# First attention: Q, K and V projected from fp16 pairs in place of rounded fp32 pairs

## What was changed

The two parts of the normed input and of the weights of Q, K and V become fp16 tiles. The weights are multiplied by 64 before they are split, and whoever reads the projections from PSUM multiplies by 1/64. GpSimd gets one more instruction per head for the scaled copy (512 columns for an even, 1024 for an odd period), and the same once in the norm phase; the rest of the change is the type of tiles, a scale on the ScalarE copies, and a three-operand form on VectorE.

```diff
@@ class Beside: gpsimd
+        for to, w, factor in self.scales:
+            self.nc.gpsimd.tensor_scalar(to, w, factor, None, ALU.mult).then_inc(self.is_scaled, 1)
+        if self.scales:
+            pool.wait_ge(self.is_scaled, len(self.scales))
@@ class Attention0Weights
-        self.qk_hi = [m.sb(f"wqk_hi{i}", [P, KC, 2, P], F32R) for i in range(2)]
-        self.qk_lo = [m.sb(f"wqk_lo{i}", [P, KC, 2, P], F32R) for i in range(2)]
-        self.v_hi, self.v_lo = m.sb("wv_hi", [P, KC, 2 * P], F32R), m.sb("wv_lo", [P, KC, 2 * P], F32R)
+        self.qk_hi = [m.sb(f"wqk_hi{i}", [P, KC, 2, P], F16) for i in range(2)]
+        self.qk_lo = [m.sb(f"wqk_lo{i}", [P, KC, 2, P], F16) for i in range(2)]
+        self.v_hi, self.v_lo = m.sb("wv_hi", [P, KC, 2 * P], F16), m.sb("wv_lo", [P, KC, 2 * P], F16)
+        self.scaled = m.sb("scaled", [P, 1024])
@@ attention0_phase, gpsimd, SPLIT
                     nc.gpsimd.tensor_tensor(wo_gated[:], w[:, -D:], gate64[:], ALU.mult).then_inc(gated, 1)
+                    wide = 1024 if parity else 512
+                    nc.gpsimd.tensor_scalar(scaled[:, 0:wide], w[:, 0:wide], W_SCALE, None, ALU.mult).then_inc(w_scaled, 1)
+                    pool.wait_ge(w_scaled, n + 1)
                     pool.wait_ge(w_hi_ready[parity], (2 + parity) * (i + j + 1 - parity))
-                    nc.gpsimd.tensor_tensor(wqk_lo[parity][:].rearrange("p k c n -> p (k c n)"), w[:, 0:512],
-                                            f32(wqk_hi[parity][:]).rearrange("p k c n -> p (k c n)"), ALU.subtract)
+                    nc.gpsimd.tensor_tensor(wqk_lo[parity][:].rearrange("p k c n -> p (k c n)"), scaled[:, 0:512],
+                                            wqk_hi[parity][:].rearrange("p k c n -> p (k c n)"), ALU.subtract)
...
@@ scalar, SPLIT
-                    nc.scalar.activation(wqk_hi[parity][:].rearrange("p k c n -> p (k c n)"), w[:, 0:512], ACT.Copy).then_inc(w_hi_ready[parity], 1)
+                    nc.scalar.activation(wqk_hi[parity][:].rearrange("p k c n -> p (k c n)"), w[:, 0:512], ACT.Copy,
+                                         scale=W_SCALE).then_inc(w_hi_ready[parity], 1)
...
@@ scalar, QK (V alike)
-                    nc.scalar.activation(out, ps_aux[:, n % AB], ACT.Copy).then_inc(aux_hi, 1)
+                    nc.scalar.activation(out, ps_aux[:, n % AB], ACT.Copy, scale=1.0 / W_SCALE).then_inc(aux_hi, 1)
@@ vector, QK (V alike)
-                    nc.vector.tensor_tensor(lo[:, h % 2, tok], ps_aux[:, n % AB], hi[:, h % 2, tok], ALU.subtract).then_inc(aux_free, 1)
+                    nc.vector.scalar_tensor_tensor(lo[:, h % 2, tok], ps_aux[:, n % AB], 1.0 / W_SCALE, hi[:, h % 2, tok],
+                                                   ALU.mult, ALU.subtract).then_inc(aux_free, 1)
@@ adaln_program
-            h_hi = m.sb("h_hi", [P, KC, T], F32R)
-            h_lo = m.sb("h_lo", [P, KC, T], F32R)
+            h_hi = m.sb("h_hi", [P, KC, T], F16)
+            h_lo = m.sb("h_lo", [P, KC, T], F16)
```

More of the change, by code:

```diff
@@ L32, with leading @@
 LOWEST = -3e38
+W_SCALE = 64.0
 def f32(ap):
     return ap.bitcast(F32)
+def leading(ap):
+    return f32(ap) if ap.dtype == F32R else ap
 class Memory:
@@ L180, with __init__ @@
 class Beside:
-    def __init__(self, loads=(), gated=(), splits=()):
-        self.loads, self.gated, self.splits = loads, gated, splits
+    def __init__(self, loads=(), gated=(), splits=(), scales=()):
+        self.loads, self.gated, self.splits, self.scales = loads, gated, splits, scales
     def open(self, nc, m):
@@ L189, in open @@
         self.loaded, self.is_gated, self.hi_ready = m.sem("w_loaded"), m.sem("w_gated"), m.sem("w_hi_ready")
+        self.is_scaled = m.sem("w_scaled")
     def sync(self, sp):
@@ L205, in gpsimd @@
             pool.wait_ge(self.hi_ready, n + 1)
-            self.nc.gpsimd.tensor_tensor(lo, w, f32(hi), ALU.subtract)
+            self.nc.gpsimd.tensor_tensor(lo, w, leading(hi), ALU.subtract)
 def norm_phase(nc, name, x, ident, shift_scale, h_hi, h_lo, beside, stats):
@@ L255, in _ @@
                 nc.vector.tensor_tensor(h_lo[:, k, b * QB:(b + 1) * QB], h32[:, n % 2],
-                                        f32(h_hi[:, k, b * QB:(b + 1) * QB]), ALU.subtract).then_inc(lo_ready, 1)
+                                        leading(h_hi[:, k, b * QB:(b + 1) * QB]), ALU.subtract).then_inc(lo_ready, 1)
         @block.tensor
@@ L402, in beside @@
         v = [w[:].rearrange("p k n -> p (k n)") for w in (self.v_hi, self.v_lo)]
-        return Beside([(stage[:], w_odd[0])], splits=[(*qk, stage[:, 0:512]), (*v, stage[:, 512:1024])])
+        scaled = self.scaled
+        return Beside([(stage[:], w_odd[0])], scales=[(scaled[:], stage[:, 0:1024], W_SCALE)],
+                      splits=[(*qk, scaled[:, 0:512]), (*v, scaled[:, 512:1024])])
 def attention0_phase(nc, w, w_even, w_odd, x, h_hi, h_lo, ident_bf, ident_h, mask_q, mask_t, gate_row, stats):
@@ L421, in attention0_phase @@
         m = Memory(nc, ctx, "a0", reuse=True)
-        stage, wqk_hi, wqk_lo, wv_hi, wv_lo = w.stage, w.qk_hi, w.qk_lo, w.v_hi, w.v_lo
+        stage, wqk_hi, wqk_lo, wv_hi, wv_lo, scaled = w.stage, w.qk_hi, w.qk_lo, w.v_hi, w.v_lo, w.scaled
         wo_gated = m.sb("wo_gated", [P, D])
@@ L449, in attention0_phase @@
         w_loaded = [m.sem("w_loaded_even"), m.sem("w_loaded_odd")]
-        gated, w_ready = m.sem("gated"), m.sem("w_ready")
+        gated, w_ready, w_scaled = m.sem("gated"), m.sem("w_ready"), m.sem("w_scaled")
         w_hi_ready = [m.sem("w_hi_ready_even"), m.sem("w_hi_ready_odd")]
@@ L525, in step @@
                     nc.gpsimd.tensor_tensor(wo_gated[:], w[:, -D:], gate64[:], ALU.mult).then_inc(gated, 1)
+                    wide = 1024 if parity else 512
+                    nc.gpsimd.tensor_scalar(scaled[:, 0:wide], w[:, 0:wide], W_SCALE, None, ALU.mult).then_inc(w_scaled, 1)
+                    pool.wait_ge(w_scaled, n + 1)
                     pool.wait_ge(w_hi_ready[parity], (2 + parity) * (i + j + 1 - parity))
-                    nc.gpsimd.tensor_tensor(wqk_lo[parity][:].rearrange("p k c n -> p (k c n)"), w[:, 0:512],
-                                            f32(wqk_hi[parity][:]).rearrange("p k c n -> p (k c n)"), ALU.subtract)
+                    nc.gpsimd.tensor_tensor(wqk_lo[parity][:].rearrange("p k c n -> p (k c n)"), scaled[:, 0:512],
+                                            wqk_hi[parity][:].rearrange("p k c n -> p (k c n)"), ALU.subtract)
                     if parity:
-                        nc.gpsimd.tensor_tensor(wv_lo[:].rearrange("p k n -> p (k n)"), w[:, 512:1024],
-                                                f32(wv_hi[:]).rearrange("p k n -> p (k n)"), ALU.subtract)
+                        nc.gpsimd.tensor_tensor(wv_lo[:].rearrange("p k n -> p (k n)"), scaled[:, 512:1024],
+                                                wv_hi[:].rearrange("p k n -> p (k n)"), ALU.subtract)
                     nc.gpsimd.tensor_tensor(wo_lo[parity][:], wo_gated[:], wo_hi[parity][:], ALU.subtract).then_inc(w_ready, 1)
@@ L664, in step @@
                         act.wait_ge(aux_filled, place["V", 0, NT // 2 - 1] + 1)
-                    nc.scalar.activation(wqk_hi[parity][:].rearrange("p k c n -> p (k c n)"), w[:, 0:512], ACT.Copy).then_inc(w_hi_ready[parity], 1)
+                    nc.scalar.activation(wqk_hi[parity][:].rearrange("p k c n -> p (k c n)"), w[:, 0:512], ACT.Copy,
+                                         scale=W_SCALE).then_inc(w_hi_ready[parity], 1)
                     if parity:
-                        nc.scalar.activation(wv_hi[:].rearrange("p k n -> p (k n)"), w[:, 512:1024], ACT.Copy).then_inc(w_hi_ready[parity], 1)
+                        nc.scalar.activation(wv_hi[:].rearrange("p k n -> p (k n)"), w[:, 512:1024], ACT.Copy,
+                                             scale=W_SCALE).then_inc(w_hi_ready[parity], 1)
                     act.wait_ge(gated, at(place[s], "W") + 2)
@@ L680, in step @@
                     t = slice(2 * s[2], 2 * s[2] + 2)
-                    nc.scalar.activation(v_hi[EVEN][:, t, 0:P], src[:, :, 0], ACT.Copy)
+                    nc.scalar.activation(v_hi[EVEN][:, t, 0:P], src[:, :, 0], ACT.Copy, scale=1.0 / W_SCALE)
                     if s[2] == 0 and h >= 2:
                         act.wait_ge(v_copied, 2 * at(place["VCOPY", h - 1], "VC") + 2)
-                    nc.scalar.activation(v_hi[NEXT_ODD][:, t, 0:P], src[:, :, 1], ACT.Copy).then_inc(aux_hi, 1)
+                    nc.scalar.activation(v_hi[NEXT_ODD][:, t, 0:P], src[:, :, 1], ACT.Copy, scale=1.0 / W_SCALE).then_inc(aux_hi, 1)
                 elif kind == "EXP":
@@ L732, in step @@
                     t = slice(2 * s[2], 2 * s[2] + 2)
-                    nc.vector.tensor_tensor(v_lo[EVEN][:, t], src[:, :, 0], v_hi[EVEN][:, t, 0:P], ALU.subtract)
-                    nc.vector.tensor_tensor(v_lo[NEXT_ODD][:, t], src[:, :, 1], v_hi[NEXT_ODD][:, t, 0:P], ALU.subtract).then_inc(aux_free, 1)
```

(4 more changed lines are left out.)

## The program it belongs to

```python
h = _layernorm(x, axis=-1) * (1 + ca) + sa
q = jnp.einsum('bsd,hed->bhse', h, W_Q)      # h: (1, 2048, 256), W: (16, 128, 256)
k = jnp.einsum('bsd,hed->bhse', h, W_K)
v = jnp.einsum('bsd,hed->bhse', h, W_V)
scores = jnp.einsum('bhse,bhme->bhsm', q, k) * scale
scores = jnp.where(causal, jnp.float32(-1000000000.0), scores)
pattern = jax.nn.softmax(scores, axis=-1)
z = jnp.einsum('bhsm,bhme->bhse', pattern, v)
x = x + ga * jnp.einsum('bhse,hde->bsd', z, W_O)
```

## Baseline

| of the profiled execution | |
|---|---|
| its own time / its span | 2749.97 us / 2748.2 us |
| busy: PE, DVE, ACT, POOL | 92%, 69%, 54%, 36% |
| 130 to 1450 us (most of the first attention): PE, DVE, ACT, POOL busy | 1256.45, 989.20, 860.24, 692.06 of 1320 us |
| granted clock there | 0.98 |
| mean weight load of a 128x128 fp32r tile (L563) / of an fp16 tile (L609) | 200 ns / 98 ns |
| GpSimd, low part of one 128x512 weight (L527 at 299.92 us), idle before it | 1.27 us, 0.53 us |
| GpSimd, first rounding copy of a 128x512 weight (L203 at 36.51 us) | 0.73 us |
| DVE, low part of K or Q, 128x512 from PSUM (L727), median | 692 ns |
| DVE, three-operand update of x, 128x512 from PSUM (L754), mean | 682 ns |

### Its profile

How to read it: one execution, slowest core, us unless ns; L and a number is a source line. 1 busy time by engine, 2 the same in 40 slices (tenths; PEclk the granted TensorE clock), 3 DMA queues, 4 the chain that set the end, 5 groups by cost and what they waited for, 6 DMA issues and landing times. The chain is left out here.

```text
span 2748.2 us, 56377 instructions
## 1 busy us (share of the span) xinstructions
PE 2522.3 (92%) x19976; PEld 1564.1 (57%) x19976; DVE 1902.9 (69%) x3690; ACT 1481.6 (54%) x2662; POOL 1002.0 (36%) x987
## 2 busy tenths in 40 slices
PE   6899999999999999999977999769988987999999
PEld 5577677776777767777753444522222224566665
DVE  4777867678776777767867664458777874765544
ACT  3466756666666666666764443314646565533322
POOL 1255645456454554545655667300001002420000
PEclk9999999999999999999988999757879898999999
DMA  3000000000000000000016446210000000432221
GB/s 107 1 11 8 12 8 11 2 8 12 7 11 2 7 12 7 11 3 7 11 58 129 127 127 136 82 46 1 23 2 24 1 1 30 139 105 67 62 66 50
DMA packets 51891, 105.64 MB, mean 38 GB/s; under 512 B 9288, under 2 KB 13512, under 8 KB 51592
## 3 DMA queue, kind: packets, MB, share of 16 engines
q1 hardware_dynamic: 50376, 100.96, 12.8%
q0 software_dynamic: 1216, 0.79, 0.1%
HBM read 94.84 MB, written 6.68 MB: 37 GB/s over the span
## 5 line engine op out<-in xcount | busy, mean ns | idle before, releaser
L539 POOL TENSOR_TENSOR a_p_lo<-a_p,a_p_hi 128x512 f16<-128x512 f32 (+3 forms) x640 | 650.3, 1023 | 657.5 <-ACT a_p_hi L693 655.0
L768 DVE TENSOR_TENSOR a_s<-a_ps_s,a_neg_rows 128x512 f32<-128x512 f32 (+3 forms) x640 | 387.1, 606 | 148.8 <-PE a_ps_s L613 99.0
L692 ACT ACTIVATE a_p<-a_s 128x512 f32<-128x512 f32 (+3 forms) x640 | 359.9, 562 | 210.2 <-DVE a_s L768 209.4
L1715 DVE TENSOR_REDUCE a_partial<-a_ps_m 128x1 f32<-128x512 f32 (+3 forms) x640 | 349.0, 604 | 104.0 <-PE a_ps_m L1639 61.9
L626 PE MATMUL a_ps_z<-a_v_hi,a_p_hi 128*128 128x129 f16 x2176 | 398.7, 221 | 3.4 <-DVE a_zn L778 3.4
L628 PE MATMUL a_ps_z<-a_v_hi,a_p_lo 128*128 128x129 f16 x2176 | 397.4, 220 | 0.0
L627 PE MATMUL a_ps_z<-a_v_lo,a_p_hi 128*128 128x128 f16 x2176 | 396.8, 219 | 0.0
L1696 ACT ACTIVATE a_p<-a_ps_s 128x1024 f32<-128x1024 f32 (+3 forms) x320 | 268.2, 894 | 221.8 <-PE a_ps_s L1666 220.6
L742 DVE TENSOR_REDUCE a_partial<-a_ps_aux 128x1 f32<-128x512 f32 (+3 forms) x640 | 361.2, 601 | 0.0
L693 ACT ACTIVATE a_p_hi<-a_s 128x512 f16<-128x512 f32 (+3 forms) x640 | 354.0, 553 | 0.0
L626 PEld LDWEIGHTS a_ps_z<-a_v_hi,a_p_hi 128*128 128x128 f16 x2176 | 212.5, 98 | 52.7 <-issue 17.5
(11 more groups left out here) (345 smaller groups left out, 5598.2 us busy)
## 6 DMA issues: line engine op xcount, KB each, us to landing
f_cw<-cw SPq DMA_DIRECT2D x160, 256.0 KB, 3.8
w_stage<-in_f_chunks SPq DMA_DIRECT2D x25, 384.0 KB, 3.4
wa_stage_odd<-in_w_odd SPq DMA_DIRECT2D x10, 640.0 KB, 3.9
f_experts<-in_f_experts SPq DMA_DIRECT2D x8, 512.0 KB, 9.8
f_cw<-cw SPq DMA_DIRECT2D x16, 224.0 KB, 3.0
wa_stage_even<-in_w_even SPq DMA_DIRECT2D x9, 384.0 KB, 3.0
set_wmod<-in_wmod SPq DMA_DIRECT2D x2, 1536.0 KB, 9.2
f_cw<-cw SPq DMA_DIRECT2D x16, 192.0 KB, 2.7
```

The source lines that it names most:

```text
L539: nc.gpsimd.tensor_tensor(p_lo[:, u % PR, c:QB], p32[:, u % EB, c:QB], p_hi[:, u % PR, c:QB], ALU.subtract).then_inc(p_lo_ready, 1)
L692: nc.scalar.activation(p32[:, u % EB, c:QB], s32[:, u % SR, c:QB], ACT.Exp, scale=scale)
L768: nc.vector.tensor_tensor(s32[:, u % SR, c:QB], ps_s[:, u % SB, c:QB], neg_rows[:, h % 2, qb * QB + c:(qb + 1) * QB], ALU.add).then_inc(s_ ...
L1715: nc.vector.tensor_reduce(partial[:, h % 2, h // 2, qt % TPB, kb:kb + 1], ps_m[:, place[step] % AB, 0:max_keys1(qt, kb)], AX_X, ALU.max).t ...
```

## Expected

TensorE was taken to bound the first attention: 17 us from the steady rate and 15 us from the turns gained, 6 us to VectorE waits and 1 us to the start given back; likeliest 2724 us, between 2708 and 2741.

## On the chip

The edit saved 0.68% of the run time.

The changed kernel takes 2731.54 us (median of 12 runs, 2726.89 to 2740.75) against 2749.7 us (12 runs, 2742.75 to 2757.46): a ratio of 0.9932, 95% interval 0.9917 to 0.9946. That is 18.2 us less, where some 25 us had been forecast. In the profiled executions the span goes from 2748.2 to 2725.8 us; the last write to x in the first attention comes at 1408.4 us in place of 1428.3, so 19.9 us of the 22.4 are gained in the part that was changed.

The account below looks back on a forecast made before the run.

Parts of the forecast that it names:

- The steady rate: Q, K and V projections in the first attention: each of 1536 fp16 matmuls starts 0.011 us sooner, 17 us less.
- The turn into a projection: Where fp16 work gives way to a projection: uncovered 4-byte weight loads cost 21 us, of which 15 us counted as gained.
- What is given back: First attention and start: 6 us lost to waits for VectorE and 1 us to the start.
- waits for VectorE: Row maxima of the first attention: TensorE, with shorter matmuls, would wait for VectorE there, 6 us given back.
- the start: Before the first projection: GpSimd scales 1024 columns before splitting them, 1 us given back.
- GpSimd's scaled copies in the heads: One per head, 0.7 to 1.5 us, falling partly into GpSimd's 0.53 us wait for ScalarE; no time given back.
- The way to the other side: Longer weight split delays low parts, TensorE waits 2 us in 16 heads, entry excess stays: 2765 us; slower by over 0.5%: 0.04.
- Three-operand subtractions on VectorE: VectorE's three-operand form on 512 columns from PSUM: 682 ns against 692 ns now, so no effect.

## Afterwards

### Why the prediction was right in its direction and range, and 7 us too far

**Main cause.** The change makes the kernel faster because TensorE is what limits the first attention, and each of the 1536 projection matmuls takes less time in fp16 than in fp32r although it has the same columns. In the steady stream, at full clock, start to start: 512 columns 0.2315 us before and 0.2159 after, 256 columns 0.1194 and 0.1092 (worked out from the timelines, over 118 and 116 Q or K blocks and 64 V blocks each). 768 x 15.6 ns + 768 x 10.2 ns = 19.8 us of TensorE time; the ten or so Q or K blocks at half the clock, where both types start every 0.43 us, gain nothing, so it is about 19. That is most of the 23.1 us by which projections and score products together became shorter, 663.0 to 639.9 us. With some 5 us more at the turns between types and some 6 us given back, both below, it makes 18 us, against 18.2 by the medians and 19.9 in the profiled executions up to the end of the first attention.

**The steady rate was right.** It was forecast as 0.011 us per matmul, 17 us; it measures about 19 us, 15.6 ns for Q and K and 10.2 ns for V. For V no row stood behind the forecast: that it came so near is luck.

**The turn into a projection was sized wrongly; this is the step that failed.** A turn is an fp32r product that follows an fp16 one. The prediction read the longer mean duration of the first product of a group (465 against 409 ns; 307 against 282) as time lost while the 200 ns weight load of a 4-byte tile was not covered, 21 us in all, and counted 15. Most of that excess is an overlap of records, not a wait: the first fp32r product is recorded 0.02 us after the start of the score product in front of it. Over both steps there is 0.44 us before and 0.43 after. So it does not hold here that a first matmul's longer duration is its wait for its weights. With products of zeros of 512 columns put ahead of 256 more fp32r products, each such turn cost some 26 ns beyond the zeros (at most 40 by the interval), not 190. Behind short matmuls a turn does cost time: with zeros of 128 columns ahead of 640 products it cost 67 ns more in fp32r than in fp16. In the kernel before, 88 of the 155 runs of projections stand behind a matmul of 128 columns. There the two steps are, in the median, 71 ns (Q, K) and 66 ns (V) longer in fp32r, of which 16 and 10 ns are the steady rate: 60 x 55 + 28 x 56 ns = 5 us. The other 67 stand behind one of 512 columns, and there the two steps are 16 and 10 ns longer, the steady rate and nothing else. The term was 15 us and is 5 to 6. That the uncovered load is what costs the time behind short matmuls fits these numbers, but was not shown by itself.

The Trainium skill ("TensorE: Matmul & The Clock Gate", section "Weight-path perf modes — Fast Weight Load (FWL) and DoubleRow") says that the fast way of loading weights is on for 128 weights of a type other than FP32. The loads here agree: 200 ns for an fp32r tile and 98 ns for an fp16 one.

**What is given back was sized about right, and laid in the wrong place.** The prediction gave back 6 us to waits for VectorE because a faster TensorE would outrun the row maxima, 1 us to the start, and nothing to GpSimd's scaled copies in the heads. Measured: the start is 1.1 us slower from GpSimd's first work on the weights to the first projection (15.5 against 14.4 us, and 14.2 with the scaled copy there left out). TensorE's waits for the row maxima grow from 20.0 to 23.1 us; without the copies in the heads they are 19.8 us, as before the change. So it is not TensorE's speed but GpSimd's copy that makes them. The copy, estimated at 0.7 to 1.5 us, takes 1.49 us for 512 columns and 2.77 for 1024. It shifts GpSimd's run of the low parts of the exponentials (the subtractions that write `a_p_lo`) onto VectorE's subtraction for the low part of z (median 976 ns in place of 682). That delays the maxima by 0.53 us in each of the seven long heads, in which V is projected for the next two, and by 0.14 us in each of seven short ones: 4.7 us. 1.1 + 4.7 = 5.8 us against the 7 us forecast. That the sum is so near is luck, as its larger part has another cause than the forecast gave it. A short stretch at the lower clock in one more head than before (six in place of five) adds some 1.7 us in the profiled execution; that may be chance.

The Trainium skill ("SBUF — State Buffer", section "SBUF: two separate sides") says that VectorE, with two inputs in SBUF or in a two-port mode, and GpSimd exclude each other on a shared pair of ports. The trace agrees as far as it shows durations: 0.68 us with GpSimd at rest, 1.36 us beside its subtractions.

**The way to the other side** was a longer weight split that delays the low parts and makes TensorE wait 2 us in each of 16 heads, while the excess at the turns stays. Of the first half a wait exists, through VectorE and not through the products that read the low parts, and at 0.53 us in seven heads and 0.14 in seven others. Of the second, the excess went, but only 5 to 6 of the 15 us counted for it were time. Leaving the copies in the heads out brings the kernel to 2721.9 us, a ratio to before of 0.9893 (0.9878 to 0.9908) against 0.9932 (0.9917 to 0.9946) with them. That is 10 us, of which the shifted subtraction explains about 5: from the first projection to the last write to x in the first attention it is 1356.0 us with the copies in the heads and 1350.7 without. The rest is not settled.

**Three-operand subtractions on VectorE** for the low parts of Q and K cost 692 ns in the median, as the two-operand ones did: nothing, as forecast.

### What to carry to other kernels

Where TensorE is the limit and products are of float32 precision in three parts, fp16 parts with a scale beat fp32r parts at equal columns, here by 16 ns in 232 and 10 ns in 119; the turn into fp32r cost time only behind short matmuls, some 55 to 67 ns each. Take such rates from start to start over a whole block, and when the first matmul of a group looks long, measure from the start of the matmul ahead of it before calling it a wait. And where the new type needs one more pass on an engine with slack, look at what that engine's shifted work will then overlap: a copy of 1.5 us on GpSimd cost TensorE 0.5 us in each of seven heads, through a VectorE instruction that neither reads nor writes the copied tile.

### What was not expected of the hardware

An fp32r matmul of 512 columns was not at the rate of an fp16 one even in a steady stream with loads of 190 ns well inside its 0.23 us; the surplus is 15.6 ns at 512 columns and 10.2 ns at 256, at full clock. In the first blocks, at half the clock, both types start every 0.43 us. Why the surplus has this form was not tried.

TensorE's clock dip behind a 3 us idle time is worth 1.6 to 1.7 us per head, and whether it came differed between heads of one execution with the same instructions: two long heads of the kernel before, 93.6 us at 0.98 and 92.0 us at 1.00.
